# Layer 0 attention: the first head's turned block is copied and split earlier in ScalarE's and VectorE's order

### What does this kernel compute?

```python
# layer 0, attention
scores = jnp.einsum('bqhd,bkhd->bhqk', q, k) * scale
scores = scores + slopes[None, :, None, None] * rel[None, None]
scores = jnp.where(causal[None, None], scores, jnp.float32(-1e+30))
probs = jax.nn.softmax(scores, axis=-1)
out = jnp.einsum('bhqk,bkhd->bqhd', probs, v).reshape(B, S, D_MODEL)
return jnp.einsum('bsd,ed->bse', out, Wout)
# layer 0, feed-forward branch
gate = jax.nn.silu(jnp.dot(x, gate_proj))
up = jnp.dot(x, up_proj)
return jnp.dot(gate * up, down_proj)
# layer
x = x + s * silu(g)
```

### What does the change do?

In ScalarE's order the copy of the first head's turned block of pair s-1 moves from behind the work of `fill(s, 0)` to a place between the exponentials of the two heads of pair s. In VectorE's order the low half of this block moves from behind the work of `fill(s, 0)` to right behind the masks of pair s. TensorE's, GpSimd's and the DMA queues' orders are as they were.

```diff
@@ ScalarE
                 if s < NS:
                     exps(s, 0)
+                if 0 <= s - 1 < NS:
+                    turned_hi(s - 1, 0)
+                if s < NS:
                     exps(s, 1)
                 for p in range(3):
-                    if p == 1 and 0 <= s - 1 < NS:
-                        turned_hi(s - 1, 0)
                     for it, half in late:
                         hidden_hi(it, half)
                     late = []
@@ VectorE
                 if s == 0:
                     value_lo(B - 1, 0)
                     value_lo(B - 1, 1)
+                if 0 <= s - 1 < NS:
+                    turned_lo(s - 1, 0)
                 for p in range(3):
-                    if p == 1 and 0 <= s - 1 < NS:
-                        turned_lo(s - 1, 0)
                     if p == 2 and s % 4 == 1 and s >= 5:
                         normalise(s // 4 - 1)
```

### What did one profiled run look like?

The page is one execution under the profiler, slowest core; times in us unless marked ns, Lnnn a source line. Parts: engine busy times, 40 slices in busy tenths (PEclk is TensorE's granted clock), DMA queues, the critical chain, the costliest instruction groups (busy, mean ns, idle before and its releaser), DMA issues.

```text
span 1194.5 us, 19758 instructions
## 1 busy us (share of the span) xinstructions
PE 1125.6 (94%) x6680; PEld 920.3 (77%) x6680; DVE 850.9 (71%) x2371; ACT 567.2 (47%) x1421; POOL 579.5 (49%) x435
## 2 busy tenths in 40 slices
PE   6997899998999999678999999999999999999998
PEld 5786777876877877557888888788888887888886
DVE  6976576766676666577686777676776777676777
ACT  4425455454545456153544535445545454454353
POOL 5766754453536352273733534627345436255241
PEclk9998999999999999889999999999999999999999
DMA  7257555526353431340200201102003002011021
GB/s 254 99 186 212 144 179 137 171 80 174 107 177 119 130 98 72 110 152 1 80 10 16 73 1 36 54 1 63 27 2 87 2 18 71 1 44 45 1 89 71
DMA packets 47619, 101.37 MB, mean 85 GB/s; under 512 B 6048, under 2 KB 14880, under 8 KB 47520
## 3 DMA queue, kind: packets, MB, share of 16 engines
q1 hardware_dynamic: 47520, 100.11, 27.6%
HBM read 85.40 MB, written 14.68 MB: 84 GB/s over the span
## 4 chain that ended last, share of the span: by engine, by line
PE 35%; DVE 8%; ACT 6%; POOL 3%; issue 3%; DMA 2%; SPq 0%; DVEq 0%; ACTq 0%; POOLq 0%
PE c_gp L147 8%; PE c_gp L149 8%; PE c_gp L148 8%; ACT c_pr L1505 4%; PE c_gp L1439 3%; DVE c_cross L1612 3%; POOL a_w_l L1774 2%; PE c_s_ps L1412 2%; PE c_t_ps L1429 2%; DVE c_p_l L1651 2%; DMA c_w_raw<-in_w 2%; PE c_gp L1443 1%; DVE c_q_rot L1619 1%; PE c_s_ps L147 1%; PE c_s_ps L149 1%
## 5 line engine op out<-in xcount | busy, mean ns | idle before, releaser
L147 PE MATMUL c_gp<-xnT_h,a_w_h 128*128 128x512 f32 x384 | 156.3, 407 | 6.8 <-DVE c_v_l L1623 5.0
L149 PE MATMUL c_gp<-xnT_h,a_w_l 128*128 128x512 f32 x384 | 152.8, 398 | 0.0
L148 PE MATMUL c_gp<-xnT_l,a_w_h 128*128 128x512 f32 x384 | 151.9, 396 | 0.0
L1505 ACT ACTIVATE c_pr<-c_pr,c_negm 128x128 f32<-128x128 f32 (+1 forms) x256 | 113.0, 443 | 40.4 <-DVE c_negm L1634 40.1
L1774 POOL TENSOR_TENSOR a_w_l<-c_w_raw,a_w_h 128x512 fp32r<-128x512 f32 x77 | 99.7, 1300 | 59.1 <-ACT a_w_h L1480 59.1
L794 ACT ACTIVATE a_pr<-a_pr,a_negm 128x128 f32<-128x128 f32 (+1 forms) x256 | 98.9, 449 | 57.3 <-DVE a_negm L943 57.3
L1785 POOL TENSOR_TENSOR c_q_rot<-c_q_rot,c_cross 128x512 f32<-128x512 f32 x64 | 82.9, 1296 | 85.4 <-DVE c_q_rot L1619 85.3
L1612 DVE TENSOR_TENSOR c_cross<-c_gp,c_sin 64x512 f32<-64x512 f32 x160 | 110.2, 689 | 7.1 <-PE c_gp L149 3.5
L949 DVE TENSOR_TENSOR a_pT_l<-a_t_ps,a_pT_h 128x384 f16<-128x384 f32 x128 | 71.2, 556 | 60.3 <-ACT a_pT_h L800 57.9
L147 PE MATMUL c_gp<-a_w_h,c_oT_h 128*128 128x512 f32 x256 | 104.6, 409 | 0.0
L1634 DVE CUSTOM_DVE_ANT_0 c_pr<-c_s_ps,c_causal 128x128 f32<-128x128 f32 (+1 forms) x256 | 73.9, 354 | 40.4 <-PE c_s_ps L1412 39.5
(11 more groups left out here) (185 smaller groups left out, 3116.4 us busy)
## 6 DMA issues: line engine op xcount, KB each, us to landing
c_w_raw<-in_w SPq DMA_DIRECT2D x77, 256.0 KB, 2.6
a_qT<-qs SPq DMA_DIRECT2D x64, 128.0 KB, 3.4
a_kT<-qs SPq DMA_DIRECT2D x64, 128.0 KB, 3.6
a_raw_z<-in_gu_z SPq DMA_DIRECT2D x14, 512.0 KB, 4.6
a_raw_w<-in_gu_w SPq DMA_DIRECT2D x14, 512.0 KB, 3.7
a_raw_s<-in_gu_s SPq DMA_DIRECT2D x14, 512.0 KB, 4.1
qs<-a_qs_h SPq DMA_DIRECT2D x16, 256.0 KB, 2.5
qs<-a_qs_l SPq DMA_DIRECT2D x16, 256.0 KB, 2.3
```

The lines of the kernel that those rows point to most:

```text
L147: pe.matmul(out, lh, rh, start=(k == ks[0]), stop=False)
L148: pe.matmul(out, lh, rl, start=False, stop=False)
L149: last = pe.matmul(out, ll, rh, start=False, stop=(k == ks[-1]))
L1505: act.activation(pr[:, c, at], pr[:, c, at], ACT.Exp, bias=negm[:, s % 2, i:i + 1], scale=-1.0, accum_out=psum[:, s % 2, i:i + 1]).then_in ...
```

### How long did it take before?

| what | value |
| --- | --- |
| median of 3 runs | 1196.17 us (1193.28 to 1197.45) |
| the profiled execution, its own time | 1196.6 us |
| its span in the trace | 1194.5 us |
| mean granted TensorE clock, share of full speed | 0.983 |
| TensorE matmuls busy, share of the span | 94% |
| VectorE busy | 71% |
| ScalarE busy | 47% |
| GpSimd busy | 49% |
| TensorE busy from 200 to 300 us | 94.64 us |
| TensorE busy from 300 to 400 us | 96.50 us |
| first and last turn of probabilities (L715) | 131.6 us and 475.3 us |

### What was predicted before the run?

The prediction took TensorE to set the pace in layer 0's attention, other engines mattering only where it waits for them. Its sum was 1196.2 - 11 + 2 = 1187 us, range 1181 to 1194.5.

### Faster or slower?

| | before | after |
| --- | --- | --- |
| median of 7 runs | 1196.01 us (1193.28 to 1197.45) | 1190.12 us (1188.32 to 1191.13) |
| the profiled execution, its own time | 1196.6 us | 1189.48 us |
| its span | 1194.5 us | 1187.6 us |
| mean granted TensorE clock of it | 0.983 | 0.991 |
| last turn of probabilities (L715) | 475.3 us | 468.6 us |

A forecast was written before the change was run, and what follows sets the result against it.

The forecast's parts named there:

- the prediction's picture: Layer 0 attention: the copy starts near 347.9 instead of 349.05, VectorE is free, low half done by 349.0; 0.82 us wait goes.
- Some 11 of the 14.2 us back, and 3 left: Layer 0 attention, turns' 18 waits for the low half: 11 us won; 3 left in slots where VectorE itself comes late.
- Three batches at perhaps 0.7 us cost 2 us: Output projection slots: the copy of its result out of PSUM comes about 1.4 us later, costing 2 us over three batches.
- the exponentials and the tanh come later at no cost: Second head's exponentials and the tanh come up to 1.3 us later but are needed a slot later, so cost nothing.
- The strongest way to the other side: Score and projection banks released late, 0.1 us in each of 64 slots: about 1202 us; slower by over 0.3% given 0.07.

### Why was the prediction right, and where its terms were off?

The forecast was 1187 us, from 11 us of waits won and 2 us of new cost; measured were 1190.1 us, a gain of 5.9 us where 9 were forecast. The direction was right, and so was the mechanism where the engines' order was what held the turn; both terms of the sum were mis-sized, and one cost was not foreseen. The attention runs in 64 slots of two heads each, and "turn" is TensorE's transpose of one head's block.

**The main cause of the gain.** TensorE's turn of the second head's block waits until the first head's block has been copied by ScalarE and its low half made by VectorE. In the kernel before, that copy stood behind the second head's exponentials, mostly with a tanh or another copy as well, and in some slots the low half also stood behind a product or a subtraction; the turn waited 0.4 to 0.9 us in eleven slots from slot 14 on, 7.0 us in all, and ahead of none of them had VectorE just stood for a load. With both engines changed all eleven waits are gone, and slot 40, for one, went from 5.04 to 4.30 us. With the new order in slots 12 to 63 alone the kernel took 1189.6 us, and the stretch from slot 12 to slot 63 took 283.45 us where it took 290.18 us with the old order, at a granted clock of 1.00 in both: 6.7 us. The eleven slots by themselves are 7.6 us shorter in this comparison.

**It takes both halves of the change.** That the copy would be early and VectorE free for it was the prediction's picture, and it holds only when both are changed. With ScalarE's order alone the kernel took 1196.3 us, no gain: five of the eleven waits went, but five others grew to between 0.9 and 1.2 us, since the low half stayed behind a product that the early copy had made later. With VectorE's order alone it took 1200.5 us, since VectorE then stood idle for a late copy and held its other work.

**"Some 11 of the 14.2 us back, and 3 left" was the mis-sized step.** 12.2 us were left. The forecast took the list of waits for one cause, but it held two. In the eleven slots above, with half of the sum, the engines' order was the cause. In four of the other seven, with 5.6 us, VectorE had stood at a subtraction (of the zero points, for the dequantisation) that waits for a load of raw weights; its idle time there was 11.1 us before the change. A faster TensorE comes to these subtractions earlier, and the loads come forward by less (in slot 42 TensorE was 5.5 us ahead of its old times, the load landed 4.2 us earlier): VectorE's idle time there grew to 18.2 us. After the change eight of the eleven waits, with 10.2 of the 12.2 us, have VectorE idle for such a load shortly ahead of the low half; slots 18, 42 and 49 took 0.3 to 1.0 us longer. In slot 47, 0.6 us longer, no load held VectorE: it was still busy with its own work. With all but one of the subtractions moved one filling (some six matmuls of TensorE) later, the changed kernel took 1186.9 us and the turns waited 8.1 us, so the waits for the loads cost it some 3 us. How much of that the kernel before paid too is open; with all of its subtractions later it took 1195.9 us, no less than without.

**The first twelve slots were counted with the rest.** Their pace is set by the dequantisation on GpSimd and its loads, which takes 12 to 13 us for each set of weights, or two slots: the first product of one set started at 154.16 us before and at 154.23 us after, though TensorE was 2.9 us ahead. With the new order there alone the kernel took 1195.0 us, 1 us less than before. The turns waited even longer there after the change, 12.0 us against 9.6 us (added up from the timelines; 1.7 of the 12.0 are waits for exponentials).

**"Three batches at perhaps 0.7 us cost 2 us" was too much.** The copy of the first result came 1.3 us later in its slot (1.4 was said), and the later copy did hold up VectorE, but in one batch: its wait for the store grew from 2.18 to 3.45 us, and that slot grew by 0.9 us. Two batches showed nothing.

**What was not foreseen.** Behind slot 63 the changed kernel needs 732.7 us (1187.6 - 454.88) where the one before needs 731.6 us (1194.5 - 462.92). With the new order from slot 12 on alone it is 733.1 us, and with it in slots 0 to 11 alone 731.3 us. What follows the last turn varies by as much among the profiles (718.8 to 720.3 us), so the last slots are read by themselves: from the start of slot 63 to the last turn it is 12.5 us with the old order there (in the kernel before and with the new order in slots 0 to 11 alone) and 13.8 us with the new one (in the kernel after and with it from slot 12 on alone). In this stretch the profile before has no wait of TensorE; after, a turn waits 0.47 us and a down projection 0.49 us for a hidden tile:

```profile
458.68 0.56 DVE L950 TENSOR_TENSOR a_pT_l<-a_t_ps,a_pT_h 128x384 f16<-128x384 f32 x1 [0.39 <-ACT a_pT_h L800]
459.15 0.68 DVE L972 SCALAR_TENSOR_TENSOR a_act_v<-a_act_v,a_gp 128x512 f32<-128x512 f32 x1
461.99 0.47 PE L649 MATMUL a_gp<-a_dn_h,a_hT_h 128*128 128x512 f32 x1 [0.49 <-POOL a_hT_l L1111]
```

The hidden tile is made from VectorE's product (L972), which stood ahead of the low half before the change and stands behind it now: 4.3 us after the start of the slot instead of 2.4. With VectorE's order alone the same down projection waits 0.86 us and the last turn comes at 13.5 us; with ScalarE's order alone there is no such wait and it comes at 12.5 us, as before. So this cost comes from VectorE's half of the change. The forecast had the exponentials and the tanh come later at no cost, and did not name the products behind the low half.

The terms of the two profiled executions then add up: 0.5 us won before slot 12; 7.5 us from there to slot 63, where 16 slots gave 11.3 us, five took 3.5 us back and the rest lost 0.2 us; 1.1 us lost behind it: 6.9 us in all (that 1.1 us is 1.3 us lost up to the last turn and 0.2 us won behind it). Of the 11.3 us, 7.7 are from ten of the eleven slots above and 2.3 from slot 32, where a wait of 2.03 us on a load went. A wait of 1.02 us came up in slot 33, which does not show in the sum because that slot had run at a granted clock of 0.77 before and ran at 1.00 after. Each removed wait gave about 0.2 us more than the list had for it (slot 14: 0.53 us of wait, and 5.23 us of length before against 4.51 after).

**The strongest way to the other side** was that both engines, now held in order behind TensorE's turn, would give back banks late in every slot, at 1202 us. It did not happen with both changed, but VectorE's half alone comes close in time, at 1200.5 us: VectorE is held by the late copy rather than by TensorE.

**Is it the clock?** The profiled execution after had a mean granted clock of 0.991 and the one before 0.983, so it had to be asked. Over all runs the means are 0.988 (7 runs) and 0.986 (24 runs beside the experiments). Within the runs of the kernel before, 0.001 of clock goes with 0.3 to 0.6 us, so by this it accounts for some 1.3 us of the difference at most; the kernel with the new order from slot 12 on gained its 6.4 us at 0.986.

### What carries over to other kernels?

When a result goes from engine to engine (turn, copy, low half, next turn), each engine's own queue can hold it, so all of them have to be reordered together; one alone may hold an engine for an input that is still late, and cost more than it brings. Before a list of waits is taken as the price of a change, sort it by what had held the releasing engine: here one part was order, the other a load, and the second part grew as the first went. What is moved forward in an engine's queue also moves something back: look for who waits for that. Look also at which stretches are paced by something else altogether, since a wait removed there only moves.

### What did the runs show of the hardware that was not expected?

A store can be held by a load in the same queue of SyncE that waits for something else: a tile ready at 216.5 us was stored from 218.03 us on and landed 4.7 us later, and one slot of TensorE took 10.3 us instead of 5.75. And executions of one and the same kernel differ in their granted clock, here from 0.982 to 0.989, and in their time: the kernel before ran from 1191.8 to 1198.6 us in 24 runs. The clock does not explain all of that, as 1191.8 and 1198.2 us were both measured at 0.987. In its profile one stretch at half the clock (1.2 GHz where 2.4 GHz is the full one) fell into slot 33, behind two waits of TensorE of 1.73 and 2.03 us in slots 30 and 32; the windows of slot 31 and of slot 33 (length, then busy us and instructions of TensorE's matmuls and weight loads, VectorE, ScalarE and GpSimd, granted clock, DMA share, GB/s):

```profile
278.62:284.35 5.73, 5.73 (x48) 4.62 (x46) 3.98 (x15) 2.41 (x7) 5.19 (x3) 1.00 0.16 60
290.89:298.10 7.21, 7.21 (x47) 5.72 (x45) 3.59 (x14) 3.10 (x7) 0.00 (x0) 0.77 0.80 218
```

The granted clock was 0.77 in the second and the slot was 1.5 us longer. TensorE shows as busy all through it, so such time looks like work on the page and not like idle time.
